# Attention steps ordered by a list schedule, the last key and query columns fetched later, and PSUM bank 3 as a late second home of the small steps

**Profiler page.** The page is one execution under the profiler, slowest core; times in us unless marked ns, Lnnn a source line. Parts: engine busy times, 40 slices in busy tenths (PEclk is TensorE's granted clock), DMA queues, the critical chain, the costliest instruction groups (busy, mean ns, idle before and its releaser), DMA issues.

```text
span 229.9 us, 4832 instructions; the slowest of 8 cores (223.1 to 229.9 us)
## 1 busy us (share of the span) xinstructions
PE 182.6 (79%) x1400; PEld 93.4 (41%) x1400; DVE 151.2 (66%) x277; ACT 114.8 (50%) x228; POOL 80.8 (35%) x106
## 2 busy tenths in 40 slices
PE   7946989697889897998437969889797979778741
PEld 2302334232333234555214647563554545545411
DVE  2387798699999945463543856792868973253635
ACT  2466797987668114641002645484543247554410
POOL 0746499767999861200203132030110101010000
PEclk9985799979999999999756979999999999999975
DMA  5600000000000000169870000000000001000000
GB/s 165 224 7 0 1 1 4 0 0 0 0 3 0 0 3 0 47 144 199 136 114 6 4 2 3 4 0 4 1 3 1 3 1 26 1 4 0 14 6 6
DMA packets 7399, 6.55 MB, mean 28 GB/s; under 512 B 1008, under 2 KB 6672, under 8 KB 7376
## 3 DMA queue, kind: packets, MB, share of 16 engines
q1 hardware_dynamic: 6260, 5.39, 10.5%
q10 hardware_dynamic: 1116, 0.87, 1.6%
HBM read 4.64 MB, written 1.57 MB: 27 GB/s over the span
## 4 chain that ended last, share of the span: by engine, by line
PE 37%; DVE 24%; issue 17%; ACT 9%; DMA 7%; POOL 1%; DVEq 1%; ACTq 1%; SPq 1%; POOLq 0%
PE ps L1332 6%; DVE state L840 5%; DVE part_max L934 4%; DMA state<-max_t 4%; PE ps L1313 3%; PE ps L1292 3%; PE ps L1167 3%; DMA state<-qk_dram 3%; PE ps L1105 2%; DVE ps L825 2%; PE ps L1101 2%; ACT state L686 2%; PE ps L1149 2%; ACT decay L609 2%; PE ps L1157 2%
## 5 line engine op out<-in xcount | busy, mean ns | idle before, releaser
L934 DVE TENSOR_REDUCE part_max<-ps 128x4 f32<-128x512 f32 x72 | 46.5, 684 | 19.0 <-PE ps L1296 9.7
L686 ACT ACTIVATE state<-ps 128x512 f32<-128x512 f32 x72 | 38.6, 597 | 24.1 <-PE ps L1313 22.8
L488 POOL TENSOR_TENSOR read<-state,c_sb 128x512 f32<-128x512 f32 x28 | 35.6, 1286 | 11.8 <-DVE state L840 10.5
L1167 PE MATMUL ps<-read,early 128*128 128x512 f32 x64 | 34.1, 617 | 1.0 <-POOL read L488 0.4
L1292 PE MATMUL ps<-k_stack,state 128*128 128x512 bf16 (+3 forms) x104 | 30.1, 341 | 5.9 <-DVE part_max L934 2.7
L541 POOL TENSOR_SCALAR_AFFINE_SELECT state<-state 128x1024 f32<-128x1024 f32 x8 | 8.7, 1092 | 58.6 <-ACT state L686 58.6
L1313 PE MATMUL ps<-state,k_stack 128*128 128x128 bf16 x288 | 23.3, 224 | 5.6 <-DMA state<-max_t 4.8
L1332 PE MATMUL ps<-state,v_aug 128*32 128x128 f32 x576 | 22.9, 282 | 2.0 <-ACT state L686 1.3
L1313 PEld LDWEIGHTS ps<-state,k_stack 128*128 128x128 bf16 x288 | 18.8, 100 | 12.7 <-issue 10.3
L1149 PE MATMUL ps<-bc_parts,pick 128*128 128x512 bf16 x32 | 13.3, 415 | 10.6 <-DVE state L840 7.9
L825 DVE TENSOR_TENSOR ps<-u,ps 128x512 f32<-128x512 f32 x23 | 15.6, 681 | 3.5 <-PE ps L1149 3.4
(11 more groups left out here) (216 smaller groups left out, 276.1 us busy)
## 6 DMA issues: line engine op xcount, KB each, us to landing
late<-late_in SPq DMA_DIRECT2D x1, 937.0 KB, 4.5
state<-qk_dram SPq DMA_DIRECT2D x6, 96.0 KB
state<-qk_dram SPq DMA_DIRECT2D x3, 192.0 KB
k_stack<-qk_dram SPq DMA_DIRECT2D x3, 192.0 KB
xs<-xs_in ACTq DMA_DIRECT2D x2, 256.0 KB, 3.7
qk_dram<-parts_home SPq DMA_DIRECT2D x4, 128.0 KB, 1.9
qk_dram<-parts_home SPq DMA_DIRECT2D x2, 256.0 KB, 4.8
early<-early_in SPq DMA_DIRECT2D x1, 336.0 KB, 5.0
```

Source lines behind the costliest of these rows:

```text
L488: pool.tensor_tensor(read[:, k % READS, :], state[:, k, :], c_sb[:, k % COPIES, :], ALU.mult)\
L686: act.activation(probs[:, e % PROBS, quad * QUAD:(quad + 1) * QUAD, :].rearrange("p h q -> p (h q)"), ps[:, x % 3, :], ACT.Exp, scale=SCAL ...
L934: dve.tensor_reduce(part_max[:, first[0], first[1]:first[1] + 4], ps[:, 3 + n % 3, :].rearrange("p (b k) -> p b k", b=4), AX.X, ALU.max)\
L1167: last = pe.matmul(ps[:, h, :], ident, read[:, k % READS, :], start=False, stop=(n == NS - 1))
```

**Starting point.**

- time, median of 2 runs: 237.12 us (236.87 to 237.38)
- time of the profiled execution: 231.53 us
- its span on the slowest core (5): 229.9 us
- spans of the 8 cores: 223.1 to 229.9 us
- mean granted TensorE clock of the cores: 0.913 to 0.958
- TensorE busy: 182.6 us, 79%
- VectorE busy: 151.2 us, 66%
- ScalarE busy: 114.8 us, 50%
- GpSimd busy: 80.8 us, 35%

**Computes.**

```python
x = silu(group_norm(mamba(x))) + x          # conv of 2 taps, selective scan with 16 states
t = to_tokens(x)                            # 1024 tokens x 64
q, k, v = split(layer_norm(t) @ w_attn)     # 8 heads
att = softmax(where(causal, q @ k.T / sqrt(8), -inf))
t = t + (att @ v) @ w_proj
n = layer_norm(t)
top_p, top_i = top_k(softmax(n @ router_w + router_b), 2)
t = t + sum_k(top_p / sum(top_p) * (n @ expert_w + expert_b)[top_i])
```

**Change tried.** The slots go. `attention_steps` lists every step of the attention with its engine, an assumed duration and the steps it depends on; `attention_program` simulates the engines when the kernel is built, always takes the step that can start first (of those, the one due first), and writes down an order for each engine, which that engine then follows. It also assigns each small step a bank: 7 always, or 3 once the last maximum unit is reduced; each of the two banks has its own pair of semaphores. The row expert matmul becomes a step of its own, and the projection is added up in PSUM with the `out` step and its VectorE addition goes. The last 512 key and query columns are fetched in two pieces of 256, the first after block 0's maxima have landed and the second after block 1's. In the Mamba part the second half's convolution, with 3 matmuls on zeros behind it, comes before the replications, and some steps between the scan's units move by one or two units. The other lines of the diff, which replace bank 7 and its counters by the assigned bank, are left out, as are the epilogue's entries in `attention_steps`.

```diff
 COLUMNS = (slice(0, 256), slice(256, 512), slice(512, 1024))
+PIECES = (slice(0, 256), slice(256, 512), slice(512, 768), slice(768, 1024))
...
-MAX_PER_SLOT = 2
-LAG = 5
-TASK_LAG = 2
...
-STEPS = {'heads': 1, 'attn_t': 1, 'centre': 1, 'variance': 2, 'router': 1, 'project': 1, 'expert': 1}
-HEADS_LAG = 2
...
+PE_LATENCY, ENGINE_LATENCY, LANDING = 0.3, 0.15, 2.2
+
+
+def attention_steps():
+
+    steps = {}
+
+    def add(kind, arg, engine, us, *after):
+        steps[kind, arg, engine] = (us, [step for step in after if step is not None])
+
+    def column(n):
+        return 0.22 * n / QB
+    for n, (i, blocks) in enumerate(MAX_UNITS):
+        runs = len({h for h, _ in blocks})
+        masks = sum(j == i for _, j in blocks)
+        first = n == 0 or MAX_UNITS[n - 1][0] != i
+        add("max", n, "PE", 0.06 * runs + column(4) + 0.11 * masks, ("max", n - 1, "PE") if n else None,
+            ("max", n - MAX_BANKS, "DVE") if n >= MAX_BANKS else None)
+        last = n + 1 == len(MAX_UNITS) or MAX_UNITS[n + 1][0] != i
+        add("max", n, "DVE", 0.7 + (0.25 if last else 0), ("max", n, "PE"), ("max", n - 1, "DVE") if n else None,
+            ("maxima", ORDER[ORDER.index(i) - 2], "POOL") if last and ORDER.index(i) >= 2 else None)
+    last_max = {i: max(n for n, (k, _) in enumerate(MAX_UNITS) if k == i) for i in ORDER}
+    for n, i in enumerate(ORDER):
+        before = ORDER[n - 1] if n else None
+        add("maxima", i, "POOL", 1.4, ("max", last_max[i], "DVE"), ("maxima", before, "PE") if n else None)
+        add("maxima", i, "PE", 0.1, ("maxima", i, "POOL"))
+        add("maxima", i, "ACT", 0.8, ("maxima", i, "PE"))
+        add("landed", i, "DMA", LANDING, ("maxima", i, "ACT"), ("landed", before, "DMA") if n else None)
...
+    for e, (i, j) in enumerate(EXP_UNITS):
+        add("exp", (i, j), "PE", 0.45, ("exp", EXP_UNITS[e - 1], "PE") if e else None,
+            ("landed", i, "DMA") if i == j else None, ("exp", EXP_UNITS[e - 2], "ACT") if e >= 2 else None)
+        add("exp", (i, j), "ACT", 1.2, ("exp", (i, j), "PE"), ("exp", EXP_UNITS[e - 1], "ACT") if e else None,
+            ("value", EXP_UNITS[e - PROBS], "PE") if e >= PROBS else None)
+        if i == j:
+            add("select", i, "POOL", 1.1, ("exp", (i, j), "ACT"))
+    for n, (i, j) in enumerate(VALUE_UNITS):
+        m = ORDER.index(i)
+        first = n == 0 or VALUE_UNITS[n - 1][0] != i
+        add("value", (i, j), "PE", 0.53, ("value", VALUE_UNITS[n - 1], "PE") if n else None, ("exp", (i, j), "ACT"),
+            ("select", i, "POOL") if i == j else None, ("sums", ORDER[m - 1], "ACT") if first and m else None)
...
+BANKED = {"maxima": "ACT", "heads": "DVE", "attn_t": "ACT", "centre": "ACT", "variance": "ACT", "router": "DVE",
+          "expert": "DVE", "out": "DVE", "mix": "ACT", "kept_t": "ACT", "bias": "DVE"}
+
+
+def attention_program():
+
+    steps = attention_steps()
+    due = {}
+
+    def due_at(step):
+        if step not in due:
+            kind, arg, _ = step
+            if kind == "exp":
+                due[step] = SLOT * EXP_UNITS.index(arg)
+            elif kind == "value":
+                due[step] = SLOT * (EXP_UNITS.index(arg) + 1)
+            elif kind == "max":
+                i = MAX_UNITS[arg][0]
+                units = [n for n, (k, _) in enumerate(MAX_UNITS) if k == i]
+                last = EXP_UNITS.index((i, i)) - MAX_LEAD
+                span = max(ORDER.index(i) - 1, 1) + 1
+                due[step] = SLOT * (last - span * (1 - (arg - units[0] + 1) / len(units)))
+            else:
+                due[step] = max(due_at(other) + steps[other][0] + ENGINE_LATENCY for other in steps[step][1])
+                if kind == "centre" and step[2] == "PE":
+                    due[step] += GROUP_DELAY
+        return due[step]
+    free = {"PE": 0.0, "DVE": 0.0, "ACT": 0.0, "POOL": 0.0}
+    finish, order = {}, {engine: [] for engine in free}
+    banks, home, opened = {bank: 0.0 for bank in MISC_BANKS}, {}, MAX_BANKS == 2
+    pending = sorted(steps, key=due_at)
+    while pending:
+        best, now = None, min(free.values())
+        for step in pending:
+            kind, arg, engine = step
+            us, after = steps[step]
+            if any(other not in finish for other in after):
+                continue
+            ready = max([finish[other] + (0 if other[2] == engine else PE_LATENCY if other[2] == "PE" else ENGINE_LATENCY)
+                         for other in after], default=0.0)
+            if engine == "PE" and kind in BANKED:
+                usable = [bank for bank in banks if bank == 7 or opened]
+                if not usable:
+                    continue
+                bank = min(usable, key=lambda b: banks[b])
+                ready = max(ready, banks[bank] + ENGINE_LATENCY)
+            start = max(ready, free.get(engine, 0.0))
+            key = (max(start, now), due[step])
+            if best is None or key < best[0]:
+                best = (key, start, step, bank if engine == "PE" and kind in BANKED else None)
+        _, start, step, bank = best
+        kind, arg, engine = step
+        finish[step] = start + steps[step][0]
+        if engine in free:
+            free[engine] = finish[step]
+            order[engine].append((kind, arg))
+        if engine == "PE" and kind in BANKED:
+            home[kind, arg] = bank
+            del banks[bank]
+        elif kind in BANKED and engine == BANKED[kind]:
+            banks[home[kind, arg]] = finish[step]
+        elif step == ("max", len(MAX_UNITS) - 1, "DVE"):
+            opened = True
+        pending.remove(step)
+    return order, home, max(finish.values())
+
+
+MAX_BANKS = 3
+SLOT, MAX_LEAD = 2.5, 4.5
+GROUP_DELAY = 10.0
+MISC_BANKS = (7, 5) if MAX_BANKS == 2 else (7, 3)
+ROW_BANKS = (3, 4) if MAX_BANKS == 2 else (4, 5)
+PROGRAM, MISC_BANK, PROGRAM_US = attention_program()
+MISC_ORDER = {bank: [step for step in PROGRAM["PE"] if step[0] in BANKED and MISC_BANK[step] == bank] for bank in MISC_BANKS}
+MAXIMA_ORDER = [arg for kind, arg in PROGRAM["PE"] if kind == "maxima"]
+EXPERT_ORDER = [arg for kind, arg in PROGRAM["PE"] if kind == "expert"]
...
+                    sp.dma_start(q_stack[3 * DH * turn:3 * DH * (turn + 1), :, PIECES[c]],
+                                 rows[0, 0:3 * DH, :, PIECES[c]]).then_inc(stack_in[c], 16)
...
-                for c in range(1, len(COLUMNS)):
-                    sp.wait_ge(parts_out[c], 16 * 3)
+                for c in range(1, len(PIECES)):
+                    if c < len(COLUMNS):
+                        sp.wait_ge(parts_out[c], 16 * 3)
+                    if c >= 2:
+                        sp.wait_ge(max_in[(c - 2) % 2], 16)
                     for turn in range(3):
                         fetch_queries(c, turn)
...
-                        elif kind == "project":
-                            rows, cols = tokens_of(arg)
-                            dve.wait_ge(x1_ready, 1)
-                            dve.tensor_tensor(t2[rows, cols], x1[rows, cols], ps[rows, 7, cols], ALU.add)\
-                               .then_inc(misc_emptied, 1)
...
-                            dve.tensor_tensor(out_sb[rows, cols], t2[rows, cols], ps[rows, 7, cols], ALU.add)\
-                               .then_inc(misc_emptied, 1)
...
+                    elif kind == "out":
+                        rows, cols = tokens_of(arg)
+                        dve.wait_ge(x1_ready, 1)
+                        dve.tensor_tensor(out_sb[rows, cols], x1[rows, cols], ps[rows, misc_bank(kind, arg), cols], ALU.add)\
+                           .then_inc(misc_emptied[misc_bank(kind, arg)], 1)
...
                 dt_matmul(0)
+                add_bias(1, 1, halves_rows)
+                conv_matmul(1)
+                for _ in range(WARM_MIDDLE):
+                    pe.matmul(ps[:, 2, :], zeros[:, 0:P], zeros[:, :], start=True, stop=True)
                 for k in range(AHEAD):
                     replicate(k)
                 def second_bias(h):
                     pe.wait_ge(bc_resting, h + 1)
                     add_bias(DT_BANKS[h], 2, ones_rows)
 
-                def second_conv(h):
-                    add_bias(h, h, halves_rows)
-                    conv_matmul(h)
-
-                second = {1: (second_conv, 1), 5: (bc_matmul, 1), 8: (second_bias, 1), 9: (dt_matmul, 1),
-                          13: (gate_matmul, 1)}
+                second = {6: (bc_matmul, 1), 8: (second_bias, 1), 9: (dt_matmul, 1), 13: (gate_matmul, 1)}
                 for k in range(UNITS + BEHIND):
                     if k + AHEAD < UNITS:
...
+                    if number:
+                        pe.wait_ge(misc_emptied[misc_bank(kind, arg)], number)
+                    elif misc_bank(kind, arg) == 7:
                         pe.wait_ge(v_ready, 1)
                     else:
-                        pe.wait_ge(misc_emptied, number)
-                    bank = ps[:, 7, :]
+                        pe.wait_ge(weights_mixed, 4)
```

(100 more changed lines are left out.)

297 lines of the change are left out of this document (143 added, 154 removed).

**After the run.** The kernel now needs 7.9% less time.

| | before | after |
|---|---|---|
| time, median (lowest to highest) | 233.73 us, 10 runs (231.72 to 237.38) | 214.64 us, 11 runs (213.54 to 217.6) |
| ratio after to before | | 0.9208 (95% interval 0.9169 to 0.9247) |
| time of the profiled execution | 231.53 us | 217.6 us |
| span of the slowest core, profiled | 229.9 us (core 5) | 215.7 us (core 4) |
| the median core's span in the same | 225.5 us | 210.3 us |

The kernel is 7.9% faster, 18.5 us of 233.7 (the two medians differ by 19.1).

The account below looks back on a forecast made before the run. TensorE was taken to bound the attention stage. From 237.1 us, 6 for the first maxima's transfer, 1 for the clock and 4 for order, second bank and projection, 11 us together, gave 226 us, range 216 to 234.

Parts of the forecast that it names:

- The two places: In the attention stage: the start, waiting on the first block's row maxima, and the order of steps, where TensorE idles.
- a quarter of the idle time, 4 us: Windows 140 to 220 us: of 16 us TensorE idle, list schedule, second bank and folded projection win 4 us.
- the second home: Second bank for small steps, only late, after the last maximum; included in the 4 us with list schedule and projection.
- The tail stays: Last window, 6.8 us idle on TensorE: the serial chain of the last block, expected to stay.
- The transfer of the first maxima: Attention start: holding back later columns leaves about 4 us of a 9.96 us wait, so 6 us gone.
- the other side: Attention order from assumed durations: in-order engines stand behind unready steps, eating the 11 us, giving 243 us; slower by over 2%: 0.07.
- The clock, 1 us: Start of attention: the granted clock, 0.58 then 0.74 in the window behind, should rise earlier, worth 1 us.
- the TensorE work stayed the same: Whole kernel: the TensorE work itself was to stay nearly the same.
- the quarters held back arrived in time: Third and fourth quarters of query and key columns, needed only after 20 maximum units, should arrive in time.
- the Mamba part counts for next to nothing: Ahead of attention: the second convolution moved before the scan was put at 0.

**Why the prediction was right in kind and too small.**

Forecast were 226 us from 237.1, 4.6% faster, in a range of 216 to 234 us. Measured were 214.64 us and 7.9%. The two places were the right ones, the start and the order of the steps; the size of the second was not. The base of 237.12 us was the median of two runs that turned out to be the two slowest of ten. From the 233.73 us of all ten the same 11 us would have given 222.7 us, so 3.4 us of the distance in absolute times are the base and the rest is the gain, 18.5 us where I had summed 11.

**The main cause.** The order of the steps, together with the second bank of the small steps. A small step is a transposition, projection, layer norm, router, expert or output step; all of them share one PSUM bank, in the new kernel two near the end. Maximum, exponential and value units are the large pieces of attention work. With the whole change but the slots' order and one bank put back, the kernel took 225.82 us (ratio 0.9612 against 0.9208), so order and bank carry 9.4 us of the 18.5. In that kernel the stretch from the first to the last exponential unit took 91.45 us, in the changed one 80.95 us. And within the order it is the place of the small steps: with maximum, exponential and value units held on TensorE in the slots' sequence and only the small steps placed by the schedule, the stretch took 82.95 us. TensorE's waits at small steps in that stretch, as medians over the cores, were 8.9 us before, 8.1 with the slots' order in the changed kernel, 1.7 with the small steps alone freed, 1.5 after; those at units were 4.65, 5.3, 5.6 and 3.85. A small step in the slots stood a fixed number of slots behind what it needs, and where that wasn't ready TensorE stood still (2.0 us at one transposition of block maxima alone). PSUM — Partial Sum Buffer in the Trainium skill, in its section "Engine vs sequencer instructions", says that matmuls start and complete in program order; the traces here agree, since no unit passed such a small step. One thing stays open: both runs changed the order of VectorE, ScalarE and GpSimd along with that of TensorE, so how much of the gain needs TensorE's order alone isn't shown.

**The step that failed: "a quarter of the idle time, 4 us" for order, bank and folded projection together.** I took 16 us of idle for the windows from 140 to 220 us, from the three of them that idle 1.7 to 2.7 us; all eight add up to 80 - 66.76 = 13.2 us on that core. And I let the schedule win a quarter with no row behind that share. Between first and last exponential it won 8.25 of 13.96 us on core 4, 59%. What would have told it was the list of what TensorE waited for: 8.9 of 13.7 us were at small steps, which could stand elsewhere, as the run with them alone set free shows. In median-core spans the parts are 7.4 us for the order (221.6 to 214.2 us) and 4.3 us for the second home (214.2 to 209.9 us), 11.7 us where I had put 4 for both and the projection (9.4 us by the ratios). About 2.5 us more are left between the kernels with the new fetch alone and with everything but the order; they may be the folded projection, which no run had alone.

**The second home, the second bank of the small steps, counted for little: wrong.** I called it late, which it is (9 of 44 small steps use bank 3), and late is where it pays. With the list schedule made for one home the kernel took 218.83 us (ratio 0.9314), and the stretch from the last exponential to the end was 18.35 us against 14.90 us. The last block's first small step then stands behind the other blocks' leftovers in bank 7. Under the slots one bank didn't cost that much (16.20 us with the slots' order put back): the second home pays for leftovers that this schedule puts last. "The tail stays" came out near, 16.00 us before and 14.90 after, but only because of the second home.

**The transfer of the first maxima, "6 of 9.96 us": too large.** The 9.96 us were the row of the slowest core's chain. TensorE didn't stand idle through them: it waited 4.8 us for that transfer on this core and 0 to 4.1 us on the others, and otherwise worked on maximum units or waited for the second quarter of the columns. After the change a wait for it is listed on only one core, 0.4 us. From first maximum to first exponential unit the median core went from 11.35 to 8.95 us. The same place in time order before and after, core 4 (start us, us, what; in brackets the idle time just before). Before, `L1347` is the transposition, `L1292` the first maximum unit on the second quarter, `L1313` the first exponential unit:

```profile
108.88 0.22 PE L1347 MATMUL ps<-ident_bf,max_parts 128*24 128x128 bf16 x1 [0.22 <-POOL max_parts L525]
...
110.79 0.48 PE L1292 MATMUL ps<-k_stack,state 128*128 128x384 bf16 x1 [1.70 <-DMA k_stack<-qk_dram]
...
116.36 0.61 PE L1313 MATMUL ps<-state,k_stack 128*128 128x128 bf16 x8 [2.31 <-DMA state<-max_t]
```

After, `L1406` is that maximum unit, `L1465` the transposition, `L826` the issue of the transfer; the first exponential unit starts at 119.9 us:

```profile
115.94 0.48 PE L1406 MATMUL ps<-k_stack,state 128*128 128x384 bf16 x1 [2.85 <-DMA k_stack<-qk_dram]
...
116.55 0.28 PE L1465 MATMUL ps<-ident_bf,max_parts 128*24 128x128 bf16 x1
...
117.26 0.87 ACTq L826 DMA_DIRECT2D state<-max_t  x1
```

The list schedule puts seven maximum units ahead of the first maxima's transposition, where the slots had six. The seventh needs the second quarter of the columns, whose arrival the schedule doesn't know; TensorE waits 0.8 to 2.8 us for it on 5 of the 8 cores, with the transposition behind. So the first transfer is issued 1.8 us later in the median core (4.60 to 6.40 us from the first maximum unit). This is the mechanism that I had named for the other side, an order from assumed durations that stands behind an unready step, but here it costs next to nothing. In the slots TensorE waits for the same quarter right behind the transposition, and further maximum units stand ahead of the first exponential: from issue to first exponential the kernels with the new fetch took 4.1 and 3.95 us in the slots' order, 2.55 us in the new one. In all, from first maximum to first exponential, it was 8.70 and 8.55 us in the slots' order and 8.95 us in the new one, a difference below that between the cores (7.5 to 10.6 us). The fetch as a whole is worth less than the 7 us that I gave it and its clock: alone in the kernel before 4.8 us of the median core's span (ratio 0.9816), and its undoing in the changed kernel 4.4 us, or 2.2 us by the ratios (0.9300 against 0.9208). That the bulk fetch issued by SyncE delays a small transfer issued by ScalarE fits DMA: Bandwidth & Descriptors in the Trainium skill, in its section "Issuing engines are not separate DMA queues": transfers of different engines "ultimately run on the same 16 DMA engines and interleave with each other". The traces agree: from issue to first user it was 6.75 us with all columns under way, 2.55 us with the last half held back.

**The clock, 1 us: of the right order.** In the first 20 us from the first exponential the granted clock was, as the median over the cores, 0.82 before, 0.92 with the new fetch alone, 0.88 in the changed kernel with the old fetch, 0.975 after. It lies between the chip's two levels, 1.2 and 2.4 GHz (0.5 and 1.0), as an average over that stretch. What it is worth shows on core 6 of the kernel before, which had the full clock from the first exponential to the last:

```profile
116.90:207.20 90.30, 74.47 (x1006) 47.36 (x1019) 58.91 (x122) 47.27 (x102) 13.99 (x33) 1.00 0.04 7
```

Its stretch took 90.3 us where the median core's took 92.25. So the clock can give about 2 of the 11.3 us by which the stretch became shorter, and isn't the main cause. The kernel with the slots' order and the new fetch says the same: a clock of 0.93 there, and a stretch of 91.45 us.

**Right:** the TensorE work stayed the same (182.6 to 183.0 us busy); the quarters held back arrived in time, with one wait of 0.3 us on one core; the Mamba part counts for next to nothing (215.97 us without its change, ratio 0.9187).

**What to carry to other kernels.**

Where the busiest engine works in program order and still idles, add up its waits by the step at which it stood, and ask of each whether the step could stand later with ready work in its place. The sum of those waits, and not a share of the idle time, is the estimate: here 8.9 us, of which 7.4 went. Check first that a listed wait lies in the stretch: one of 2.3 us here belonged to what came before. A second buffer for serial leftovers is priced at the end of the kernel, by what stands in front of the last chain's first step, not by how seldom it is used. And a row of the critical chain isn't what the busy engine loses by it: of 9.96 us of transfer TensorE stood waiting for 4.8. The same holds for a new wait: one of 2.8 us in front of a transfer looked like a loss, and most of it came back behind the transfer. Compare the whole way between two fixed points.

**What the runs showed of the hardware that I had not expected.**

In the changed kernel a transfer of 24 partitions and 128 columns in bf16 took 2.4 to 2.7 us from issue to its first user on all 8 cores, with the last half of the columns held back and the second quarter landed. With the bulk fetch under way, in the kernel before, it was 5.6 to 10.3 us (on one core the user wasn't waiting for it). The bulk traffic adds not only time but a spread between the cores, and the kernel's time is that of the slowest core. Part of that spread only moved: from the first maximum unit to the issue it was 4.6 to 4.7 us on all cores before and 4.8 to 8.0 us after, as the second quarter arrives at different times. From first maximum to first exponential unit the cores differ by 4.7 us before and 3.1 us after.
